# Three layer norms finished on GpSimd in place of VectorE, in a two-layer gated cross-attention kernel with mixture of experts

## The chip, the cores and the metric

One core of a Trainium2 chip runs the kernel. The metric is the device time of one execution in microseconds, as the median of several runs. The engines are TensorE (PE in the profile, its weight loads PEld), VectorE (DVE), ScalarE (ACT), GpSimd (POOL) and SyncE (SP). Each engine takes its instructions in program order; engines wait for each other on semaphores that the kernel sets by hand.

## The reference

Two sequences of 1024 tokens (x, 256 features, float32) go through four residual steps, each on the layer norm of the current x. The layer norm subtracts the mean of a row and divides by the root of its variance plus 1e-5; it has no weights.

```python
x = x + tanh(g_xattn[0]) * xattn0(layernorm(x), ctx, mask)     # 16 heads, softmax over 154 context tokens
x = x + tanh(g_ffn[0])   * ffn0(layernorm(x))                  # dense silu FFN + product-key experts
x = x + tanh(g_xattn[1]) * xattn1(layernorm(x), ctx, mask)     # tanh(txt + feat + b) . w for each pair, softmax, gate
x = x + tanh(g_ffn[1])   * moe(layernorm(x))                   # 8 experts, the best 2 for each token
```

## The kernel before

The 2048 tokens are 16 tiles of 128 rows. x stays in SBUF. For each tile the "front" computes the attention of layer 0, the FFN of layer 0 and the projected features of layer 1's attention. The tanh of layer 1's attention (16 units by 78 steps of 128x512, L606 on ScalarE) and its weighted sum (L1513 on TensorE, called rows here) run after that, unit by unit; from the fifth tile on they are woven into the front of a later tile.

The front is software-pipelined over three tiles. In step i it finishes the FFN of tile i, does the attention of tile j = i + 1 and begins the attention of tile l = i + 2. A hand-written order stands in a function `front` of each engine. There is a first loop of four steps (i = 0 to 3) without tanh work, where ScalarE makes some copies that VectorE makes later; then fused loops for i = 4 to 13; then step 14, without an attention norm, and step 15, without a new tile. A prologue does the attention of tile 0 and the norms for FFN 0 and attention 1.

In each step there are three layer norms: of tile j before its FFN (names with f_), of tile l before its attention (a_), and of tile i before layer 1's features (n_). Each runs like this:

- VectorE takes mean and variance (`ffn_norm`, `att_norm`, `last_norm`; the last instruction, L869, L800, L883, adds epsilon).
- GpSimd raises the variance to the power -1/2 (`rstd_f` L509, `rstd_a` L505, `rstd_n` L513) on 128x1.
- VectorE subtracts the mean and multiplies by that in one instruction on 128x256 (`ffn_xn` L873, `att_xn` L804, in `last_xn` L890). `last_xn` also saves mean and scale of the tile (L888, L889) for later.
- TensorE transposes the result (`ffn_turn` L1438, `att_turn` L1366, `last_turn` L1444), and VectorE copies it from PSUM (L877, L808, L894).

Around these, TensorE's queue in a step ends with: the transposes of the FFN's weights in two parts (`ffn_w`, L1485) with rows between, `ffn_turn(j)`, `att_turn(l)`, `ffn_out(i, 0)` (L1491), `ffn_pq(j)` (L1451), `ffn_out(i, 1)` (L1491), rows, `att_q(l)` (L1373), `ffn_sims(j)` (L1464), rows, `last_turn(i)`, `att_scores(l, 0)` (L1384), rows, `ffn_feat(i)` (L1499), rows. VectorE's queue has, in the same stretch: `ffn_norm(j)`, `att_norm(l)`, copy of the first weights (L1006), `ffn_xn(j)`, `att_xn(l)`, copy of the second (L1006), `ffn_xn_t(j)`, `att_xn_t(l)`, `ffn_pq(j)` (L898), `ffn_add(i)` (L1011), `last_norm(i)`, `att_q(l)` (L813), `last_xn(i)`, `ffn_best(j)` (from L907), and on with the large products of the FFN (4096 wide, L954, L959, L967).

GpSimd's queue in a step is `rstd_f(j)`, `rstd_a(l)`, `rstd_n(i)`, nothing else. Its scatters by indirect DMA (L538) come after all steps.

Of the kernel before, what the change touches and what calls it, by code (L numbers as in the profile page):

```python
# [7 lines left out]
ALU = mybir.AluOpType  # L8
# [7 lines left out]
P = 128  # L16
B, S, D = 2, 1024, 256
# [31 lines left out]
def build(nc, t, out):  # L49

    ctx = ExitStack()
    with ctx:
# [11 lines left out]
        def sem(name):  # L64
            return ctx.enter_context(nc.semaphore(name))


        x = words(NT * D).rearrange("p (i d) -> p i d", i=NT)
# [66 lines left out]
        a_xn = words(D)  # L135
        a_xn_t = words(D).rearrange("p (c n) -> p c n", c=DC)
        a_bn = words(6)
        a_stat = words(2)
        a_var = words(1)
        a_rstd = words(1)  # L140
# [11 lines left out]
        n_xn = words(D)  # L152
        n_xn_t = words(D).rearrange("p (c n) -> p c n", c=DC)
        n_bn = words(6)
        n_stat = words(2)
        n_var = words(1)
        n_rstd = words(1)

        f_xn = words(D)
# [94 lines left out]
        zeroed = sem("zeroed")  # L254

        a_var_ready = sem("a_var_ready")
        a_rstd_ready = sem("a_rstd_ready")
        a_xn_ready = sem("a_xn_ready")
        a_turned = sem("a_turned")
# [15 lines left out]
        a_step = sem("a_step")  # L275

        f_var_ready = sem("f_var_ready")
        f_rstd_ready = sem("f_rstd_ready")
        f_xn_ready = sem("f_xn_ready")
        f_turned = sem("f_turned")  # L280
# [18 lines left out]
        feat_made = sem("feat_made")  # L299
        f_step = sem("f_step")  # L300
        n_var_ready = sem("n_var_ready")
        n_rstd_ready = sem("n_rstd_ready")
        n_xn_ready = sem("n_xn_ready")
        n_turned = sem("n_turned")
# [184 lines left out]
        @block.gpsimd  # L489
        def _(pool):  # L490
            pool.memset(v_main[:, :, :, :], 0.0)
            pool.memset(v_short[:, :, :, :], 0.0)
            pool.memset(v_rest[:, :, :, :], 0.0)
            pool.memset(neg_half, -0.5)
            pool.memset(ones3, 1.0)
            pool.iota(steps128, [[P, NT]], base=0, channel_multiplier=0, allow_small_or_imprecise_dtypes=True)
            pool.iota(tile_no, [[1, MOE_TILES]], base=0, channel_multiplier=0, allow_small_or_imprecise_dtypes=True)
            pool.memset(zero_rows, 0.0)
            pool.iota(iota16, [[1, NX]], base=0, channel_multiplier=0,
                      allow_small_or_imprecise_dtypes=True).then_inc(ones_set, 1)  # L500


            def rstd_a(i):
                pool.wait_ge(a_var_ready, i + 1)
                nc.gpsimd.tensor_tensor(a_rstd, a_var, neg_half[:, 0:1], ALU.pow).then_inc(a_rstd_ready, 1)  # L505

            def rstd_f(i):
                pool.wait_ge(f_var_ready, i + 1)
                nc.gpsimd.tensor_tensor(f_rstd, f_var, neg_half[:, 0:1], ALU.pow).then_inc(f_rstd_ready, 1)  # L509

            def rstd_n(i):
                pool.wait_ge(n_var_ready, i + 1)
                nc.gpsimd.tensor_tensor(n_rstd, n_var, neg_half[:, 0:1], ALU.pow).then_inc(n_rstd_ready, 1)  # L513

            def front(i, one=True, two=True):
                if one:
                    rstd_f(i + 1)
                if two:
                    rstd_a(i + 2)
                rstd_n(i)  # L520

            rstd_a(0)
            rstd_f(0)
            rstd_a(1)
            with pool.Fori(0, NT - 2) as i:
                front(i)
            front(NT - 2, two=False)
            front(NT - 1, one=False, two=False)
            pool.wait_ge(zeroed, 16)
            for u in range(UNITS):  # L530
                pool.wait_ge(var4_ready, u + 1)
                nc.gpsimd.tensor_tensor(rstd4, var4, neg_half, ALU.pow).then_inc(rstd4_ready, 1)

                pool.wait_ge(slots_ready, u + 1)
                for m in range(NTU):
                    for k in range(2):
                        at = k * NT + u * NTU + m
                        pool.indirect_dma_start(out=rows_d, out_offset=bass.IndirectOffsetOnAxis(ap=slots[:, at:at + 1].bitcast(U32), axis=0),  # L538
                                                in_=rows4[u][:, m, :], in_offset=None).then_inc(scattered, 16)
            pool.wait_ge(scattered, 16 * 2 * NT)  # L540
            pool.wait_ge(out_slots_ready, 1)
            pool.wait_ge(y_stored, 16 * MOE_TILES + 16)
            for n in range(NT):
                for k in range(2):
                    at = k * NT + n
                    pool.indirect_dma_start(out=back[:, n, k, :], out_offset=None, in_=outs_d,
                                            in_offset=bass.IndirectOffsetOnAxis(ap=slots_out[:, at:at + 1].bitcast(U32), axis=0)).then_inc(gathered[n // 4], 16)
# [130 lines left out]
        def _(dve):  # L678
# [113 lines left out]
            def row_of(i):  # L792
                return x[:, i, :] if isinstance(i, int) else x[:, bass.ds(i, 1), :].rearrange("p i d -> p (i d)")
# [5 lines left out]
                att_link(i, 2, nc.vector.bn_aggr(a_stat, a_bn))  # L799
                nc.vector.tensor_scalar(a_var, a_stat[:, 1:2], EPS, None, ALU.add).then_inc(a_var_ready, 1)  # L800

            def att_xn(i):
                dve.wait_ge(a_rstd_ready, i + 1)
                nc.vector.tensor_scalar(a_xn, row_of(i), a_stat[:, 0:1], a_rstd, ALU.subtract, ALU.mult).then_inc(a_xn_ready, 1)  # L804

            def att_xn_t(i):
                dve.wait_ge(a_turned, i + 1)
                nc.vector.tensor_copy(a_xn_t[:, :, :].rearrange("p c n -> p (c n)"), pa[:, 0, 0:D]).then_inc(a_xn_t_ready, 1)  # L808
# [59 lines left out]
                first_link(i, 2, nc.vector.bn_aggr(f_stat, f_bn))  # L868
                nc.vector.tensor_scalar(f_var, f_stat[:, 1:2], EPS, None, ALU.add).then_inc(f_var_ready, 1)  # L869

            def ffn_xn(i):
                dve.wait_ge(f_rstd_ready, i + 1)
                nc.vector.tensor_scalar(f_xn, row_of(i), f_stat[:, 0:1], f_rstd, ALU.subtract, ALU.mult).then_inc(f_xn_ready, 1)  # L873

            def ffn_xn_t(i):
                dve.wait_ge(f_turned, i + 1)
                nc.vector.tensor_copy(f_xn_t[:, :, :].rearrange("p c n -> p (c n)"), pf[:, 1, 0:D]).then_inc(f_xn_t_ready, 1)  # L877
# [7 lines left out]
            def last_xn(i):  # L885
                dve.wait_ge(n_rstd_ready, i + 1)
                at = slice(i, i + 1) if isinstance(i, int) else bass.ds(i, 1)
                nc.vector.tensor_copy(mean3[:, at], n_stat[:, 0:1])  # L888
                nc.vector.tensor_copy(rstd3[:, at], n_rstd)  # L889
                nc.vector.tensor_scalar(n_xn, row_of(i), n_stat[:, 0:1], n_rstd, ALU.subtract, ALU.mult).then_inc(n_xn_ready, 1)  # L890

            def last_xn_t(i):
                dve.wait_ge(n_turned, i + 1)
# [130 lines left out]

            def attention(i):
                att_norm(i)
                att_xn(i)
                att_xn_t(i)
                att_q(i)
                layer1_setup()  # L1030
                att_shift(i, 0)
                att_shift(i, 1)
                att_scale(i)
                att_att_t(i)
                att_add(i)

            def front(i, u, one=True, two=True, copies=True):

                j, l = i + 1, i + 2
                if one:
                    att_shift(j, 0)
                ffn_picked(i)
                ffn_up(i)
                ffn_columns(i)
                if one:
                    att_shift(j, 1)
                ffn_gated(i)
                if one and copies:  # L1050
                    att_prob_t(j, 0)
                    att_prob_t(j, 1)
                ffn_weigh(i, 0)
                if one and copies:
                    att_prob_t(j, 2)
                ffn_weigh(i, 1)
                if one and copies:
                    att_prob_t(j, 3)
                ffn_silu(i, 2)
                if one and copies:  # L1060
                    att_prob_t(j, 4)
                ffn_silu(i, 0)
                if one and copies:
                    att_o(j)
                ffn_silu(i, 1)
                if one:
                    att_scale(j)
                ffn_sum(i, 0)
                if one:
                    att_att_t(j)  # L1070
                ffn_sum(i, 1)
                if one:
                    att_add(j)
                    ffn_norm(j)
                if two:
                    att_norm(l)
                if copies:
                    ffn_w_t(i, 0)
                if one:
                    ffn_xn(j)  # L1080
                if two:
                    att_xn(l)
                if copies:
                    ffn_w_t(i, 1)
                if one:
                    ffn_xn_t(j)
                if two:
                    att_xn_t(l)
                if one and copies:
                    ffn_pq(j)  # L1090
                ffn_add(i)
                last_norm(i)
                if two:
                    att_q(l)
                last_xn(i)
                if one:
                    ffn_best(j)
                last_xn_t(i)
                if one:
                    ffn_limits(j)  # L1100
                ffn_feat(i, u)
                if one:
                    ffn_rows(j)
# [2 lines left out]
            take_mask(1)  # L1106
            ffn_norm(0)
            att_norm(1)
            ffn_xn(0)
            att_xn(1)  # L1110
            ffn_xn_t(0)
            att_xn_t(1)
            att_q(1)
# [651 lines left out]
```

## Time and profile before

| | |
|---|---|
| median of 3 runs | 1771.93 us (1771.59 to 1772.19) |
| span of the profiled execution | 1764.4 us |
| VectorE busy | 1107.4 us, 63% |
| TensorE busy | 1327.4 us, 75% |
| ScalarE busy | 964.4 us, 55% |
| GpSimd busy | 97.1 us, 6% |

The profile gives the span from the first to the last instruction; the time of a run is 7.5 us longer, which lies around the span. The page's slices are 44.1 us each, each digit the busy share in tenths. The steps of the front run from about 64 to 1095 us, the rest of layer 1's attention to about 1340 us, then the experts.

### The profile page before, as it was taken

Reading aid. Unit: us, or ns where it says so; the run is one execution under the profiler, and the core shown is the slowest. Engines: PE = TensorE matmul, PEld = TensorE weight load, DVE = VectorE, ACT = ScalarE, POOL = GpSimd, SP = SyncE. Lnnn points to the kernel's source line nnn. Section 1 sums busy time; section 2 is a strip of 40 time slices with the busy share of each in tenths; the row PEclk is TensorE's granted clock in tenths of the full one; section 3 lists DMA queues with packets and bytes.
Section 4 is the critical chain, followed back from the end, with each engine's and each line's share of the span. In section 5 each row is a group of like instructions: output and inputs, shape, how many; then the busy total and the mean of one; then the engine's idle time right before and its main releaser. Section 6 shows DMA issues by size and latency. Waiting matters only on the chain.

```text
span 1764.4 us, 25585 instructions
## 1 busy us (share of the span) xinstructions
PE 1327.4 (75%) x8027; PEld 711.2 (40%) x8028; DVE 1107.4 (63%) x2416; ACT 964.4 (55%) x1454; POOL 97.1 (6%) x129
## 2 busy tenths in 40 slices
PE   4565666787887887887878876767735999999970
PEld 2343544543443443443444432111012565566540
DVE  3589779789889889889988985444043222222213
ACT  0122122598798789789789899999921011011100
POOL 0000000000000000000000000111101000000006
PEclk8677677799999999999999998777667999999995
DMA  6910000000000000000000000900001000000004
GB/s 208 362 65 0 0 0 0 1 1 2 2 2 2 10 3 1 2 2 0 10 3 0 3 3 12 389 17 27 26 9 40 31 28 28 30 31 28 27 30 134
DMA packets 47319, 69.08 MB, mean 39 GB/s; under 512 B 6706, under 2 KB 40103, under 8 KB 44700
## 3 DMA queue, kind: packets, MB, share of 16 engines
q1 hardware_dynamic: 44188, 59.95, 9.8%
q0 software_dynamic: 3072, 8.39, 1.5%
q8 instruction: 31, 0.51, 0.1%
q14 instruction: 28, 0.23, 0.0%
HBM read 38.53 MB, written 29.68 MB: 39 GB/s over the span
## 4 chain that ended last, share of the span: by engine, by line
PE 32%; ACT 24%; issue 22%; DVE 17%; ACTq 1%; POOL 1%; DMA 1%; SPq 1%; DVEq 0%; POOLq 0%
ACT arena L606 22%; PE pa L1676 8%; PE pa L1691 8%; PE pr L1513 3%; PE pf L1491 2%; DVE arena L959 2%; PE pf L1683 2%; DVE arena L954 2%; ACT arena L576 2%; DVE arena L820 2%; PE pa L1677 1%; PE pf L1451 1%; DVE arena L823 1%; DVE arena L1330 1%; PE pf L1471 1%
## 5 line engine op out<-in xcount | busy, mean ns | idle before, releaser
L606 ACT ACTIVATE arena<-arena 128x512 f32<-128x512 f32 x1248 | 775.3, 708 | 55.3 <-PE pr L1513 36.3
L1513 PE MATMUL pr<-arena 128*32 128x512 f32 x2496 | 374.8, 672 | 146.4 <-ACT arena L606 143.0
L675 ACT ACTIVATE arena<-pa 128x1024 f32<-128x1024 f32 x39 | 39.9, 1024 | 329.8 <-PE pa L1677 329.8
L1513 PEld LDWEIGHTS pr<-arena 128*32 128x32 f32 x2496 | 59.2, 113 | 329.7 <-ACT arena L606 279.0
L1676 PE MATMUL pa<-arena 128*128 x312 | 152.8, 612 | 0.8 <-DVE arena L1302 0.6
L1691 PE MATMUL pa<-arena 128*128 x624 | 141.9, 379 | 0.5 <-DVE arena L1307 0.5
L557 ACT ACTIVATE arena<-arena 128x1232 f32<-128x1232 f32 x32 | 39.4, 1230 | 164.7 <-DVE arena L823 164.7
L1691 PEld LDWEIGHTS pa<-arena 128*128 128x128 f32 x624 | 115.0, 189 | 16.0 <-issue 0.9
L1302 DVE COPY arena<-pf 128x256 f32<-128x256 f32 x39 | 16.6, 425 | 154.1 <-PE pf L1668 154.1
L1312 DVE COPY arena<-pa 128x256 f32<-128x256 f32 x39 | 16.6, 425 | 134.8 <-PE pa L1693 134.8
L1471 PE MATMUL pf<-arena 128*128 128x512 f32 x128 | 81.3, 793 | 15.5 <-DVE arena L903 15.5
L992 DVE SCALAR_TENSOR_TENSOR arena<-arena 128x2048 f32<-128x2048 f32 x32 | 72.8, 2286 | 2.3 <-ACT arena L576 1.8
L1676 PEld LDWEIGHTS pa<-arena 128*128 128x128 f32 x312 | 53.3, 191 | 48.3 <-issue 48.3
L981 DVE TENSOR_TENSOR arena<-arena,pf 128x2048 f32<-128x2048 f32 x32 | 72.5, 2278 | 0.0
L967 DVE TENSOR_TENSOR arena<-arena 128x4096 f32<-128x4096 f32 x16 | 70.8, 4425 | 0.6
L959 DVE TENSOR_TENSOR arena<-arena 128x4096 f32<-128x4096 f32 x16 | 70.7, 4417 | 0.0
L954 DVE TENSOR_TENSOR arena<-arena 128x4096 f32<-128x4096 f32 x16 | 70.6, 4415 | 0.0
L1458 PEld LDWEIGHTS pf<-arena 128*128 128x128 f32 x512 | 65.0, 209 | 9.3 <-issue 9.2
L1458 PE MATMUL pf<-arena 128*128 128x128 f32 x512 | 67.1, 294 | 0.0
L1491 PE MATMUL pf<-arena 128*128 128x256 f32 x256 | 64.6, 398 | 0.0
L576 ACT ACTIVATE arena<-arena 128x2048 f32<-128x2048 f32 x32 | 59.5, 1898 | 1.8 <-DVE arena L981 1.8
L1476 PE MATMUL pf<-arena 128*128 128x256 f32 x256 | 59.3, 383 | 0.0
(265 smaller groups left out, 1847.3 us busy)
## 6 DMA issues: line engine op xcount, KB each, us to landing
rows_d<-arena SPq DMA_DIRECT2D x1, 16512.0 KB, 51.9
arena<-in_w SPq DMA_DIRECT2D x16, 1024.0 KB, 20.7
arena<-rows_d SPq DMA_DIRECT2D x39, 128.0 KB, 2.0
outs_d<-arena SPq DMA_DIRECT2D x39, 128.0 KB, 1.7
arena<-in_x SPq DMA_DIRECT2D x2, 1024.0 KB, 11.4
out<-arena SPq DMA_DIRECT2D x4, 512.0 KB
rho_d<-arena SPq DMA_DIRECT2D x64, 20.0 KB
arena<-rho_d SPq DMA_DIRECT2D x4, 320.0 KB, 3.1
```

Source lines behind the costliest of these rows:

```text
L576: nc.scalar.activation(big2[:, h], big1[:, h], ACT.Tanh, scale=0.5).then_inc(u_tanh, 1)
L606: nc.scalar.activation(ring[:, k % RING, :], feat_t[:, u, c, :], ACT.Tanh, bias=col).then_inc(h_ready, 1)
L954: ffn_link(i, 12, nc.vector.tensor_tensor(b4, sc[:, PH:2 * PH, :].unsqueeze(2).broadcast_to([P, PH, NX, NK]), t16_.unsqueeze(3).broadcast_ ...
L959: nc.vector.tensor_tensor(b4, b4, e_in[:, :, 16:80].unsqueeze(2).broadcast_to([P, PH, NX, NK]), ALU.mult)
L981: nc.vector.tensor_tensor(bh, bh, pf_flat[:, 0:NE].unsqueeze(1).broadcast_to([P, 2, NE]), ALU.mult).then_inc(u_ready, 1)
L992: v = nc.vector.scalar_tensor_tensor(big1[:, h], big2[:, h], 1.0, big1[:, h], ALU.add, ALU.mult)
L1458: v = mm(pf_flat[:, f * P:(f + 1) * P], w_up[:, k, f * P:(f + 1) * P], f_xn_t[:, k, :], start=k == 0, stop=k == 1)
L1471: v = mm(pf[:, n, :], f_xn_t[:, k, :], de[:, k, n * 512:(n + 1) * 512], start=k == 0, stop=k == 1)
L1491: v = mm(pf[:, 2, 0:D], big2[:, e * P:(e + 1) * P], ue[:, e, :], start=False, stop=e == NE // P - 1)
L1513: v = mm(pr[32 * j:32 * j + 32, :], window[:, c, 31 - r:63 - r], ring[:, kk % RING, :], start=r == 0 and c == 0, stop=last)
L1676: mm(pa[:, n, :], row_t[:, k * P:(k + 1) * P], w1[:, bass.ds((e * DC + k) * FF + n * 512, 512)], start=k == 0, stop=False)
L1691: mm(pa[:, 2, 0:D], hid_t[:, f * P:(f + 1) * P], w2[:, bass.ds((e * FC + f) * D, D)], start=f == 0, stop=False)
```

## The change

The subtraction of the mean and the multiplication by the scale of the three norms move from VectorE to GpSimd. What was one instruction with two operations on VectorE becomes two instructions on GpSimd, the second waiting on a new semaphore for the first; the mean and the scale are broadcast along the row. GpSimd's order stays f, a, n, each norm whole before the next one. VectorE loses `ffn_xn`, `att_xn` and the last line of `last_xn`; it still saves mean and scale for layer 1. TensorE is unchanged and waits on the same semaphores.

```diff
+            def row_of(i):
+                return x[:, i, :] if isinstance(i, int) else x[:, bass.ds(i, 1), :].rearrange("p i d -> p (i d)")
+
             def rstd_a(i):
                 pool.wait_ge(a_var_ready, i + 1)
                 nc.gpsimd.tensor_tensor(a_rstd, a_var, neg_half[:, 0:1], ALU.pow).then_inc(a_rstd_ready, 1)
+                nc.gpsimd.tensor_tensor(a_xn, row_of(i), a_stat[:, 0:1].broadcast_to([P, D]), ALU.subtract).then_inc(a_centred, 1)
+                pool.wait_ge(a_rstd_ready, i + 1)
+                pool.wait_ge(a_centred, i + 1)
+                nc.gpsimd.tensor_tensor(a_xn, a_xn, a_rstd.broadcast_to([P, D]), ALU.mult).then_inc(a_xn_ready, 1)
...
-            def att_xn(i):
-                dve.wait_ge(a_rstd_ready, i + 1)
-                nc.vector.tensor_scalar(a_xn, row_of(i), a_stat[:, 0:1], a_rstd, ALU.subtract, ALU.mult).then_inc(a_xn_ready, 1)
...
             def last_xn(i):
...
                 nc.vector.tensor_copy(rstd3[:, at], n_rstd)
-                nc.vector.tensor_scalar(n_xn, row_of(i), n_stat[:, 0:1], n_rstd, ALU.subtract, ALU.mult).then_inc(n_xn_ready, 1)
```

`rstd_f` and `rstd_n` change as `rstd_a` does, `ffn_xn` goes as `att_xn` does, and the calls of `ffn_xn` and `att_xn` in the prologue and in VectorE's `front` are gone.

## Rows read from the trace of the kernel before

**Rows 1.** The page: busy shares, and the 40 slices of VectorE and ScalarE.

```profile
PE 1327.4 (75%) x8027; PEld 711.2 (40%) x8028; DVE 1107.4 (63%) x2416; ACT 964.4 (55%) x1454; POOL 97.1 (6%) x129
...
DVE  3589779789889889889988985444043222222213
ACT  0122122598798789789789899999921011011100
```

**Rows 2.** Chain that ended last, one fused tile: start, us on it, instruction.

```profile
703.92 0.22 PE pa L1366 x2
...
711.52 0.13 DVE arena L813
```

**Rows 3.** Timeline of VectorE, same tile: start, us, instruction, [idle before <-releaser].

```profile
707.70 0.69 DVE L898 COPY arena<-pf 128x512 f32<-128x512 f32 x1 [2.60 <-PE pf L1451]
...
712.16 0.41 DVE L890 TENSOR_SCALAR arena<-arena 128x256 f32 x1
712.49 0.68 DVE L907 COPY arena<-pf 128x512 f32<-128x512 f32 x1
```

**Rows 4.** Timeline of GpSimd, the same stretch.

```profile
701.34 0.55 POOL L509 TENSOR_TENSOR arena<-arena 128x1 f32<-128x1 f32 x1 [54.72 <-DVE arena L869]
...
710.99 0.55 POOL L513 TENSOR_TENSOR arena<-arena 128x1 f32<-128x1 f32 x1 [8.30 <-DVE arena L883]
766.27 0.55 POOL L509 TENSOR_TENSOR arena<-arena 128x1 f32<-128x1 f32 x1 [54.73 <-DVE arena L869]
```

**Rows 5.** GpSimd's groups: shapes, count | busy us, mean ns | idle before.

```profile
L532 POOL TENSOR_TENSOR arena<-arena 128x4 f32<-128x4 f32 x4 | 4.1, 1037 | 123.7 <-DVE arena L1174 123.7
L493 POOL MEMSET arena<- 128x1024 f32 x1 | 1.0, 957 | 0.0
...
L498 POOL MEMSET arena<- 128x256 f32 x1 | 0.3, 312 | 0.0
```

**Rows 6.** Timeline of TensorE, the same fused tile.

```profile
703.76 0.38 PE L1366 MATMUL pa<-arena 128*128 128x128 f32 x2
703.98 1.90 PE L1491 MATMUL pf<-arena 128*128 128x256 f32 x8
...
713.30 0.44 PE L1444 MATMUL pf<-arena 128*128 128x128 f32 x2
...
717.49 1.16 PE L1499 MATMUL pf<-arena 128*128 128x128 f32 x8 [1.40 <-DVE arena L894]
```

**Rows 7.** Timelines of the first loop: TensorE, VectorE and GpSimd.

```profile
249.01 3.26 PE L1491 MATMUL pf<-arena 128*128 128x256 f32 x8
...
310.80 0.69 PE L1366 MATMUL pa<-arena 128*128 128x128 f32 x2 [0.17 <-DVE arena L804]
...
255.94 0.48 DVE L1011 SCALAR_TENSOR_TENSOR arena<-pf,arena 128x256 f32 x1 [6.26 <-PE pf L1491]
...
308.84 0.55 POOL L509 TENSOR_TENSOR arena<-arena 128x1 f32<-128x1 f32 x1 [50.92 <-DVE arena L869]
309.65 0.65 POOL L505 TENSOR_TENSOR arena<-arena 128x1 f32<-128x1 f32 x1 [0.26 <-DVE arena L800]
```

**Rows 8.** Timelines of TensorE and GpSimd, prologue and last tile.

```profile
31.27 0.41 PE L1366 MATMUL pa<-arena 128*128 128x128 f32 x2 [1.70 <-DVE arena L804]
...
65.92 0.69 PE L1366 MATMUL pa<-arena 128*128 128x128 f32 x2
...
1092.14 0.44 PE L1444 MATMUL pf<-arena 128*128 128x128 f32 x2 [0.80 <-DVE arena L890]
...
30.10 0.58 POOL L505 TENSOR_TENSOR arena<-arena 128x1 f32<-128x1 f32 x1 [25.82 <-DVE arena L800]
63.99 0.57 POOL L509 TENSOR_TENSOR arena<-arena 128x1 f32<-128x1 f32 x1 [33.32 <-DVE arena L869]
```

**Rows 9.** Windows: the first loop and the fused tiles, busy us by engine, granted clock.

```profile
122.72:308.84 186.12, 118.08 (x733) 86.87 (x732) 156.07 (x319) 39.62 (x48) 5.25 (x9) 0.75 0.00 0
375.79:961.61 585.82, 474.58 (x3600) 244.64 (x3592) 522.47 (x1045) 502.08 (x765) 14.87 (x28) 0.98 0.01 3
```

More of the change, by code:

```diff
@@ L256, in build @@
         a_var_ready = sem("a_var_ready")
+        a_centred = sem("a_centred")
         a_rstd_ready = sem("a_rstd_ready")
@@ L277, in build @@
         f_var_ready = sem("f_var_ready")
+        f_centred = sem("f_centred")
         f_rstd_ready = sem("f_rstd_ready")
@@ L301, in build @@
         n_var_ready = sem("n_var_ready")
+        n_centred = sem("n_centred")
         n_rstd_ready = sem("n_rstd_ready")
@@ L509, in rstd_f @@
                 nc.gpsimd.tensor_tensor(f_rstd, f_var, neg_half[:, 0:1], ALU.pow).then_inc(f_rstd_ready, 1)
+                nc.gpsimd.tensor_tensor(f_xn, row_of(i), f_stat[:, 0:1].broadcast_to([P, D]), ALU.subtract).then_inc(f_centred, 1)
+                pool.wait_ge(f_rstd_ready, i + 1)
+                pool.wait_ge(f_centred, i + 1)
+                nc.gpsimd.tensor_tensor(f_xn, f_xn, f_rstd.broadcast_to([P, D]), ALU.mult).then_inc(f_xn_ready, 1)
             def rstd_n(i):
@@ L513, in rstd_n @@
                 nc.gpsimd.tensor_tensor(n_rstd, n_var, neg_half[:, 0:1], ALU.pow).then_inc(n_rstd_ready, 1)
+                nc.gpsimd.tensor_tensor(n_xn, row_of(i), n_stat[:, 0:1].broadcast_to([P, D]), ALU.subtract).then_inc(n_centred, 1)
+                pool.wait_ge(n_rstd_ready, i + 1)
+                pool.wait_ge(n_centred, i + 1)
+                nc.gpsimd.tensor_tensor(n_xn, n_xn, n_rstd.broadcast_to([P, D]), ALU.mult).then_inc(n_xn_ready, 1)
             def front(i, one=True, two=True):
@@ L869, in ffn_norm @@
                 nc.vector.tensor_scalar(f_var, f_stat[:, 1:2], EPS, None, ALU.add).then_inc(f_var_ready, 1)
-            def ffn_xn(i):
-                dve.wait_ge(f_rstd_ready, i + 1)
-                nc.vector.tensor_scalar(f_xn, row_of(i), f_stat[:, 0:1], f_rstd, ALU.subtract, ALU.mult).then_inc(f_xn_ready, 1)
             def ffn_xn_t(i):
@@ L1026, in attention @@
                 att_norm(i)
-                att_xn(i)
                 att_xn_t(i)
@@ L1078, in front @@
                     ffn_w_t(i, 0)
[L1079 to L1082, printed above, removed]
                 if copies:
@@ L1108, in _ @@
             att_norm(1)
-            ffn_xn(0)
-            att_xn(1)
             ffn_xn_t(0)
```

## The prediction, made before the changed kernel was run

> **What bounds the kernel now.** I read the page's busy shares and slices first [rows 1]. VectorE has the fullest slices of the front part (slices 3 to 23, some 100 to 1030 us), and ScalarE joins it from slice 8 on. GpSimd is busy for 6% of the span. Moving work from the fullest engine to the emptiest looks free, so the question is what waits for the moved work. A busy share doesn't say that; the chain of waits does.
>
> In the chain of one fused tile [rows 2] the transpose of the attention input on TensorE (L1366, 703.92) is followed up to 711.52, where VectorE's L813 takes over. Between the two TensorE works through its queue with no gap: ffn_out, ffn_pq, the second ffn_out, rows and att_q. So the transpose that consumes a_xn lies on the chain, with 7.6 us of other work queued behind it. Meanwhile VectorE waits, 2.60 us at L898 alone [rows 3]. Its instructions L873 and L804, which normalise f and a, lie ahead of such waits. The third, L890, lies where VectorE itself is the chain.
>
> From L813 on VectorE works with next to no gap until the variance of the next tile, which releases GpSimd's pow at 766.27. The tiles follow each other 64.93 us apart (701.34 to 766.27) [rows 4]. ScalarE's slices stand at 7 to 9 tenths in the fused part [rows 1]: nearly as full as VectorE, with a little room.
>
> **The change part by part.** Removed from VectorE per tile: L873, L804, L890. What one costs in a packed queue is its spacing, not its duration of 0.41 us: L890 starts at 712.16 and the next instruction at 712.49 [rows 3], 0.33 us. L890's 0.33 us is a true gain of each tile. The other two gain nothing, as VectorE only reaches its wait for TensorE earlier.
>
> Added on GpSimd per norm: a subtraction and a multiplication, 128x256 f32 each, the second waiting for the first. The trace of before shows no such operation. Nearest rows: the same kind of instruction, pow, takes 0.55 us on 128x1 [rows 4] and 1.04 on 128x4 [rows 5], so 0.16 us per element of pow and 0.39 fixed. Memsets of 128x256 and 128x1024 take 0.31 and 0.96 us [rows 5], so 0.84 ns per element written and 0.10 fixed. Call s the duration of one added operation. Lower end: no faster than a memset of the same size, 0.31 us. Upper end: the fixed 0.39 plus two reads and a write, one after another, at 0.84 ns each: 0.39 + 256 x 2.5 ns = 1.03 us. With the fixed 0.39 and one transfer it is 0.61. I take s = 0.75, an estimate: nearer the upper end, as the kind of instruction is the same, but below the middle of 0.61 and 1.03, as part of the 0.39 may belong to pow.
>
> The Trainium skill (GPSIMD Engine Reference, section 3.1) gives about 2.6 cycles of 1.2 GHz per element for a two-input operation, and its section 4.1 advises VectorE for elementwise work. For 256 elements that is an estimate of 0.55 us plus a fixed part; with 0.10 to 0.39 fixed, the sum below would come to 1795 to 1813 us. No run here shows it yet.
>
> Where it lies: GpSimd does the FFN norm of tile j completely before the attention norm of tile l. From the start of pow f to a_xn at TensorE: pow 0.55, s, a semaphore to itself 0.1, s, pow 0.55, s, 0.1, s, and 0.1 to TensorE, that is 1.4 + 4s. The 0.1 are estimates: in the first loop pow a ends at 310.30 and L1366 starts at 310.80 [rows 7], which holds an instruction like L890 (0.41) and two such hops. The FFN input is ready after 0.75 + 2s, which TensorE hardly notices in a fused tile. The attention input decides, and TensorE's queue stands behind it.
>
> Fused tiles with all three norms (10, i = 4 to 13): pow f starts at 701.34 [rows 4], so a_xn arrives at 702.74 + 4s; TensorE came to L1366 at 703.76 [rows 6]. Delay 4s - 1.02, less 0.33 for L890: 4s - 1.35. As everything from L1366 to the next pow f is one chain (TensorE to 711.52, then VectorE to 766.27), the delay adds to every period. With s = 0.75: +1.65 us.
>
> First loop (4 tiles, i = 0 to 3): pow f starts at 308.84 and L1366 came at 310.80, held there already by VectorE's L804 [rows 7]. Delay 4s - 0.56, less 0.33: 4s - 0.89, with s = 0.75 +2.11 us. Here VectorE waits 6.26 us for TensorE's L1491 [rows 7], so the queue behind the transpose is on the chain too.
>
> Prologue [rows 8]: tile 0's attention input was at TensorE at 31.27; its pow ended at 30.68, so now at 30.88 + 2s: 2s - 0.39. Before the first loop (FFN 0, attention 1) pow f began at 63.99 and L1366 at 65.92: 65.39 + 4s, so 4s - 0.53. Together +3.6 us.
>
> The third norm is wanted at L1444. In a fused tile that came at 713.30 [rows 6]; pow n starts at 710.99 [rows 4], so n_xn is now ready at 711.74 + 2s = 713.24: just hidden by att_q, the FFN's sims and rows on TensorE. With that cover gone (s = 0.9) 0.2 us fall on what follows it, whose first taker on VectorE comes some 10 us later. The last tile has no such work: L1444 came at 1092.14, held by L890 [rows 8] 0.41 us long: pow n ended some 0.62 us before. Now two operations and two hops stand there, so 2s - 0.42, +1.08 us. Tile 14 has no attention norm to wait for and only gains its 0.33.
>
> The means and scales saved at L888 and L889 still wait only for pow, which stands ahead of the new work. GpSimd issues no DMA in this part; its scatters come after it, so nothing else is queued there.
>
> Sum: 10(4s - 1.35) + 4(4s - 0.89) + (2s - 0.39) + (4s - 0.53) + (2s - 0.42) - 0.33 = 64s - 18.7. With s = 0.75: 48 - 18.7 = +29.3 us. The profiled span is 1764.4 us; the median of the runs is 7.5 above it, which lies outside the span and stays. 1764.4 + 29.3 + 7.5 = 1801.2, forecast 1801.
>
> **The rivals.**
> 1. Nothing measurable: the added operations are as short as the memset (s = 0.31) or overlap on GpSimd. Then 64 x 0.31 - 18.7 = +1.1 us, 1773. For it: the fixed part of GpSimd's short memsets is 0.10. Against: two operands read, and a dependent second step.
> 2. Faster: the freed VectorE time counts in full and the transposes are not late. That needs 1.4 + 4s below 2.42 us in a fused tile, so s below 0.26, and gives at most 3 x 0.33 us in 16 tiles: -16 us, 1756. Against: VectorE's wait at L898 [rows 3] shows where two of the three freed slots lead.
> 3. Slower still, the clock: TensorE now idles some 2 us before L1366. In the first loop, where its idle stretches are long, the granted clock is 0.75, against 0.98 in the fused tiles [rows 9], and the first eight ffn_out matmuls (L1491) take 3.26 us [rows 7] against 1.90 [rows 6]. If each fused tile falls to the lower clock there, 10 x 1.36 = 13.6 us more: 1815. Against: the gap of 1.40 us at L1499 in the same tile [rows 6].
> 4. Contention or a dearer operation: pow a takes 0.65 us in the first loop [rows 7], where VectorE's L873 runs beside it, and pow 0.55 in the fused tiles [rows 4]. Were each of the 64 added operations 0.10 longer, +6.4 us: 1808; at the upper end s = 1.03 the sum is +47, 1819.
>
> **How the numbers follow.** Forecast (s between 0.53 and 0.95): 0.68, its time 1801, 1787 to 1814 by those s. Rivals 3 and 4 beyond it: 0.22 (1814 to 1825). Rival 1: 0.06. Rival 2: 0.04. The range starts at the forecast's lower end and reaches up past the clock's 1815, short of the dearest operation: 1787 to 1817. About 0.2% (3.5 us) is what a measurement of this kernel can tell from no change: slower 0.91, same 0.06, faster 0.03.
>
> **What would show it.** In the changed profile: GpSimd's two new instructions with 0.6 to 0.95 us each, TensorE idle some 2 us before L1366's transposes with GpSimd as the releaser and nearly none before L1438's; fused tiles about 66.6 us apart; no wait of note at L1444 in fused tiles. It is wrong if the operations take below 0.35 us, if TensorE doesn't wait there, or if it waits and the period stays at 64.9 (then ScalarE, not this chain, set it).

## The result, and the profile after

| | before | changed |
|---|---|---|
| median | 1771.76 us (4 runs, 1769.52 to 1772.19) | 1798.49 us (4 runs, 1796.63 to 1799.54) |
| ratio | | 1.0153, 95% interval 1.0139 to 1.0167 |
| span of the profiled execution | 1764.4 us | 1794.7 us |
| VectorE busy | 1107.4 us | 1093.7 us |
| GpSimd busy | 97.1 us | 153.6 us |

The change makes the kernel 26.7 us slower: 1801 was forecast, 1787 to 1817 the range. VectorE lost 13.7 us of work, and next to nothing of that is seen in the time. The profiled execution of the kernel before was a short one: the spans of its 48 other runs on record are 1766.2 to 1772.1 us, and a run's time lies 1.8 to 3.1 us above its span, so that most of the 7.5 us that the prediction put around the span is this difference, and the two profiles lie 30.3 us apart where the medians lie 26.7. The page of the changed kernel, busy shares and the slices of the two engines that looked full, against [rows 1]:

```profile
PE 1330.4 (74%) x8027; PEld 711.9 (40%) x8028; DVE 1093.7 (61%) x2368; ACT 964.4 (54%) x1454; POOL 153.6 (9%) x225
...
DVE  3579779689889789889889886444133222222213
ACT  0122022498798798798798799999930101111000
```

What the new operations cost: GpSimd's groups by line (shapes, count | busy us, mean ns | idle before), against [rows 5].

```profile
L520 POOL TENSOR_TENSOR arena<-arena 128x256 f32<-128x256 f32 x16 | 9.8, 615 | 0.0
L523 POOL TENSOR_TENSOR arena<-arena 128x256 f32<-128x256 f32 x16 | 9.8, 614 | 2.3
```

s, the duration of one added operation, is 0.61 us, not 0.75; subtraction (L520) and multiplication (L523) take the same. In the timeline of GpSimd in a fused tile (start, us, instruction; the tile whose pow f started at 701.34 in [rows 4]) one sees their order:

```profile
720.86 0.55 POOL L519 TENSOR_TENSOR arena<-arena 128x1 f32<-128x1 f32 x1 [53.31 <-DVE arena L883]
721.37 0.61 POOL L520 TENSOR_TENSOR arena<-arena 128x256 f32<-128x256 f32 x1
722.13 0.61 POOL L523 TENSOR_TENSOR arena<-arena 128x256 f32<-128x256 f32 x1
722.70 0.55 POOL L511 TENSOR_TENSOR arena<-arena 128x1 f32<-128x1 f32 x1
723.22 0.61 POOL L512 TENSOR_TENSOR arena<-arena 128x256 f32<-128x256 f32 x1
723.98 0.61 POOL L515 TENSOR_TENSOR arena<-arena 128x256 f32<-128x256 f32 x1
...
787.14 0.55 POOL L519 TENSOR_TENSOR arena<-arena 128x1 f32<-128x1 f32 x1 [53.32 <-DVE arena L883]
```

Independent operations follow each other after 0.52 (pow) and 0.57 us, a little less than their durations; from a subtraction to the multiplication that waits for it it is 0.76. The tiles are now 66.28 us apart (720.86 to 787.14) instead of 64.93. TensorE in that tile, against [rows 2] and [rows 6]:

```profile
723.07 0.38 PE L1440 MATMUL pf<-arena 128*128 128x128 f32 x2
724.64 0.44 PE L1368 MATMUL pa<-arena 128*128 128x128 f32 x2 [1.20 <-POOL arena L515]
724.91 1.90 PE L1493 MATMUL pf<-arena 128*128 128x256 f32 x8
...
732.25 1.06 PE L1466 MATMUL pf<-arena 128*128 128x128 f32 x8
...
734.24 0.44 PE L1446 MATMUL pf<-arena 128*128 128x128 f32 x2
```

The FFN transpose (L1440) has no wait, the attention transpose (L1368) waits 1.20 us for GpSimd, and the third norm's transpose (L1446) has none. L1368 starts 3.78 us after pow f; in the kernel before it was 703.76 - 701.34 = 2.42. These 1.36 us are the whole of the tile's 1.35.

In the first loop the same TensorE lines read otherwise (tile i = 2, pow f at 253.56; against [rows 7]):

```profile
255.51 0.56 PE L1440 MATMUL pf<-arena 128*128 128x128 f32 x2 [1.82 <-POOL arena L523]
257.35 0.69 PE L1368 MATMUL pa<-arena 128*128 128x128 f32 x2 [1.28 <-POOL arena L515]
257.83 3.62 PE L1493 MATMUL pf<-arena 128*128 128x256 f32 x8
261.25 2.56 PE L1453 MATMUL pf<-arena 128*128 128x128 f32 x16
...
265.38 1.05 PE L1375 MATMUL pa<-arena 128*128 128x128 f32 x8
```

Here the FFN transpose waits as well, and the work behind the stall is itself slower: from L1368 to L1375 8.03 us. In the kernel before the same tile has 7.09, from L1366 to L1373:

```profile
248.53 0.69 PE L1366 MATMUL pa<-arena 128*128 128x128 f32 x2 [0.17 <-DVE arena L804]
...
255.62 1.05 PE L1373 MATMUL pa<-arena 128*128 128x128 f32 x8
```

In all four tiles of the first loop this stretch takes 7.8 to 8.1 us in the changed kernel, at a granted clock of 0.67 to 0.70; in the kernel before it takes 5.5, 7.9, 7.1 and 6.7 us, at 1.00, 0.69, 0.77 and 0.82.

From one pow f to the next, summed over the profiles before and after: the four tiles of the first loop +9.8 us (3.77, 1.57, 2.47, 1.98), the ten from i = 4 to 13 +14.9, seven of them between 1.35 and 1.39. The prologue's interval from pow f to the loop's first adds 1.8, the last two tiles up to the last pow n 1.3, and the first pow f came 0.2 us earlier. (From the first pow a to it the changed kernel takes 1.9 us longer, but its profiled execution came to that pow a 2.1 us earlier.) At the last norm of the front (pow n 1090.97 before, 1118.60 now) the changed kernel is 27.6 us behind. The last transpose, L1446, then starts 1.94 us after pow n instead of 1.17, another 0.8.

### The profile page after: what moved, and what is told of

It is laid out like the page before. It is cut to its first block, busy times and chain, and to the rows that moved or that the text cites. A ratio compares the mean times of both kernels' runs of the same rounds, so it can differ in the third digit from the quotient of the medians.

```text
span 1794.7 us, 25709 instructions
## 1 busy us (share of the span) xinstructions
PE 1330.4 (74%) x8027; PEld 711.9 (40%) x8028; DVE 1093.7 (61%) x2368; ACT 964.4 (54%) x1454; POOL 153.6 (9%) x225
## 4 chain that ended last, share of the span: by engine, by line
issue 49%; PE 25%; ACT 14%; POOL 6%; DVE 4%; DMA 1%; SPq 1%; POOLq 0%; DVEq 0%
ACT arena L624 13%; PE pa L1678 8%; PE pa L1693 8%; PE pf L1685 2%; POOL arena L564 2%; PE pa L1679 1%; PE pr L1515 1%; PE pf L1670 1%; PE pf L1493 1%; POOL arena L512 1%; POOL arena L515 1%; POOL arena L520 0%; POOL arena L511 0%; POOL arena L528 0%; PE pa L1695 0%
## 5 line engine op out<-in xcount | busy, mean ns | idle before, releaser
L1473 PE MATMUL pf<-arena 128*128 128x512 f32 x128 | 76.9, 755 | 13.9 <-DVE arena L912 13.9
L519 POOL TENSOR_TENSOR arena<-arena 128x1 f32<-128x1 f32 x16 | 8.8, 551 | 826.4 <-DVE arena L883 826.4
L1493 PE MATMUL pf<-arena 128*128 128x256 f32 x256 | 69.1, 418 | 0.0
L1460 PEld LDWEIGHTS pf<-arena 128*128 128x128 f32 x512 | 61.1, 199 | 9.3 <-issue 9.2
L564 POOL DMA_INDIRECT arena<-outs_d,arena x32 | 31.0, 969 | 388.0 <-DMA outs_d<-arena 378.5
L1460 PE MATMUL pf<-arena 128*128 128x128 f32 x512 | 63.2, 283 | 0.0
```

Of the source, the lines that this page charges most:

```text
L1460: v = mm(pf_flat[:, f * P:(f + 1) * P], w_up[:, k, f * P:(f + 1) * P], f_xn_t[:, k, :], start=k == 0, stop=k == 1)
L1473: v = mm(pf[:, n, :], f_xn_t[:, k, :], de[:, k, n * 512:(n + 1) * 512], start=k == 0, stop=k == 1)
L1493: v = mm(pf[:, 2, 0:D], big2[:, e * P:(e + 1) * P], ue[:, e, :], start=False, stop=e == NE // P - 1)
```

## Experiments

The theory that was to be tested: the cost is the lateness of the attention transpose, because TensorE's queue and then VectorE's stand behind it. Its rivals: each norm moved costs a share for GpSimd's slowness or contention, wherever it stands; or another engine sets the period. The edits stand against the kernel before for the first three, and against the changed one where a line says so. Each run stands beside runs of the kernel before on its own chip.

**One norm alone.** Three kernels move one norm each, as the diff of the change does for it, and leave the others on VectorE. Here f_only; a_only and n_only are made likewise.

```diff
+                nc.gpsimd.tensor_tensor(f_xn, row_of(i), f_stat[:, 0:1].broadcast_to([P, D]), ALU.subtract).then_inc(f_centred, 1)
...
+                nc.gpsimd.tensor_tensor(f_xn, f_xn, f_rstd.broadcast_to([P, D]), ALU.mult).then_inc(f_xn_ready, 1)
...
-                if one:
-                    ffn_xn(j)
```

> Only the FFN norm is finished on GpSimd; the attention norm and the third norm stay on VectorE as before. Chain theory (the attention transpose L1366 decides, TensorE's queue stands behind it): the FFN input itself is ready 1.94 us after pow f starts (0.52 + 0.76 + 0.61 + hop), before TensorE gets there in a fused tile (2.20); but pow a is now queued behind the two new operations, ends 2.4 us after pow f starts instead of 1.35, and VectorE's 0.41 us follow: L1366 at 2.95 instead of 2.42 in fused tiles (+0.5 x 10), and 2.95 instead of 1.96 in the first loop (+1.0 x 4), +1.0 in the prologue: +10 us, 1782. Rival (every norm moved costs a third of the 26.7, by GpSimd's slowness or contention, wherever it stands): +9 us as well, but then TensorE shows its wait at the FFN transpose, not at the attention transpose. Rival (VectorE's freed time counts): 1767.

Measured: 1787.46 us, ratio 1.0087 (1.0073 to 1.0101). TensorE in a fused tile of this kernel:

```profile
714.29 0.38 PE L1443 MATMUL pf<-arena 128*128 128x128 f32 x2
714.98 0.44 PE L1371 MATMUL pa<-arena 128*128 128x128 f32 x2 [0.31 <-DVE arena L812]
```

The wait is at the attention transpose, for VectorE, though the attention norm wasn't moved: pow a had started 1.85 us after pow f, behind the two new operations. The fused tile with this pattern takes +0.53 us (646.62 to 712.08, 65.46), as expected. The total is some 5 us more than expected: four of the ten fused intervals are 2.2 to 2.6 us longer than before. In one of these, aligned with its predecessor, VectorE's instructions hold the same distances up to its wait for L1436, where TensorE's 128x256 matmuls take 1.99 us instead of 1.13. The windows of that stretch (us, busy by engine, then the granted clock):

```profile
836.00:838.00 2.00, 1.44 (x10) 0.36 (x10) 1.89 (x3) 2.00 (x4) 0.00 (x0) 1.00 0.00 0
838.00:840.00 2.00, 1.19 (x8) 0.16 (x8) 1.97 (x3) 2.00 (x5) 0.00 (x0) 0.74 0.00 0
840.00:842.00 2.00, 2.00 (x7) 1.17 (x4) 0.80 (x2) 2.00 (x4) 0.00 (x0) 0.50 0.00 0
842.00:844.00 2.00, 2.00 (x14) 0.58 (x12) 1.18 (x4) 2.00 (x4) 0.00 (x0) 0.91 0.00 0
```

The granted clock falls to half for some 3 us, in a tile whose neighbours don't show it. The kernel before has one such tile too (i = 6, where the same matmuls take 1.89 us).

> Only the attention norm is finished on GpSimd; the FFN norm and the third norm stay on VectorE. Chain theory: pow a ends 1.32 us after pow f starts, then 0.76 + 0.61 + hop: a_xn at 2.74 against 2.42 before in fused tiles (+0.32 x 10), against 1.96 in the first loop (+0.78 x 4), +1.7 in the prologue: +8 us, 1780. With f_only's +10 that is less than the 26.7 of the whole, since the two wait for each other on GpSimd only when both are there. Rival (a third each): +9 us and additive. Rival (VectorE's freed time counts): 1767.

Measured: 1784.88 us, ratio 1.0066 (1.0053 to 1.0080). The attention transpose waits 0.16 us for GpSimd in a fused tile, and these tiles take +0.38 (expected 0.32). The first loop takes +7.0 instead of 3.1, which is 3.9 of the 5 us by which the total is larger than expected; the stalls there are dealt with below.

> Only the third norm is finished on GpSimd. Chain theory as the changed kernel's trace corrects it: L890's 0.33 us is a gain of 0.33 in each of the 4 tiles of the first loop, but in a fused tile only about 0.08, because the next instruction (the copy of the similarities) then waits for TensorE's L1464; the last tile loses about 0.8: -0.8 - 1.3 + 0.8, so 1770 to 1771, no difference to be measured. As predicted blind (0.33 in every tile): -4 us, 1768. Rival (a third each): +9 us, 1781.

Measured: 1768.80 us, ratio 0.9988 (0.9979 to 0.9997): -3.2 us, at the edge of what can be told, and no cost; 1770 to 1771 was expected, and the total alone would fit the 1768 of the blind prediction better. The tiles decide: in the undisturbed fused ones the interval changes by -0.03 to -0.08 us, as the corrected number had it and not by the -0.33 of the prediction. VectorE shows why:

```profile
711.95 0.14 DVE L897 COPY arena<-arena 128x1 f32 x1
712.26 0.69 DVE L914 COPY arena<-pf 128x512 f32<-128x512 f32 x1 [0.16 <-PE pf L1471]
```

With L890 gone the copy behind it waits for TensorE's similarity matmuls. Most of L890 had filled a wait. In the first loop the gain is there: from L1380 to the next pow f three of its tiles take 0.3 us less than in the kernel before.

In fused tiles the three single norms cost 0.53 + 0.38 - 0.06 = 0.85 us; together they cost 1.35. The rest is the f norm and the a norm queueing on one engine.

**The same GpSimd work, off the path.** Against the changed kernel, TensorE's attention transpose goes behind ffn_pq (and VectorE's copy of it behind the pq copy); GpSimd's instructions and their order stay.

```diff
                 if one:
                     ffn_turn(j)
-                if two:
-                    att_turn(l)
                 ffn_out(i, 0)
                 if one:
                     ffn_pq(j)
+                if two:
+                    att_turn(l)
```

> The changed kernel, all three norms on GpSimd, with one thing moved: TensorE transposes the attention input after ffn_pq instead of before ffn_out, and VectorE copies it after the pq copy. GpSimd is exactly as slow as in the changed kernel. Chain theory: GpSimd's 3.78 us are then covered by ffn_out and ffn_pq (about 3.6 us) and the fused tiles fall back to 64.9 us; the first loop's TensorE then waits for the FFN input only, and its clock there recovers; 1770 to 1775. Rival (contention between GpSimd and VectorE, or a dearer operation): stays at 1798, as the work and its place on GpSimd are the same.

Measured: 1773.24 us, ratio 1.0007 (0.9998 to 1.0016): 25 us below the changed kernel, with GpSimd as slow as before; the next run shows that some 6 of these are the late transpose's own. GpSimd's last operation before the attention transpose, which ends at 708.78:

```profile
708.17 0.61 POOL L515 TENSOR_TENSOR arena<-arena 128x256 f32<-128x256 f32 x1
```

TensorE in the same tile:

```profile
707.26 0.38 PE L1440 MATMUL pf<-arena 128*128 128x128 f32 x2
707.48 1.90 PE L1493 MATMUL pf<-arena 128*128 128x256 f32 x8
709.22 1.95 PE L1453 MATMUL pf<-arena 128*128 128x128 f32 x16
711.00 0.38 PE L1368 MATMUL pa<-arena 128*128 128x128 f32 x2
```

The transpose now comes 2.2 us after its input. The undisturbed fused tiles are 0.05 to 0.09 us shorter than in the kernel before. The recovery of the clock that was expected in the first loop did not come: the FFN transpose waits there, and the first eight matmuls of ffn_out take 3.20 to 3.62 us in its four tiles. Tile i = 2:

```profile
252.40 0.69 PE L1440 MATMUL pf<-arena 128*128 128x128 f32 x2 [1.35 <-POOL arena L523]
252.88 3.62 PE L1493 MATMUL pf<-arena 128*128 128x256 f32 x8
```

> Control for turn_late: the kernel before, norms on VectorE, with the attention transpose and its copy moved behind ffn_pq. Chain theory: in fused tiles TensorE worked without a gap from L1366 to L1373, so moving one instruction within that stretch changes nothing; in the first loop the wait of 0.17 to 0.4 us before L1366 goes: 0 to -2 us, 1770 to 1772. Rival (the late transpose is a gain of its own, which hid a loss in turn_late): 1765 or below.

Measured: 1765.50 us, ratio 0.9960 (0.9947 to 0.9973), -6.3 us. In the profile the fused tiles are unchanged (+0.03 us in ten), and the first loop gives 3.4 us: the attention transpose no longer waits there (0.9 us in the four tiles before), and the other 2.5 lie in the matmuls from the FFN transpose to L1373. The spans of the two profiles differ by 2.8 us (1764.4 and 1761.6); where the rest of the 6.3 lies stays open. So the late transpose is a gain of its own, larger than expected, and turn_late's level with the kernel before hides that the norms on GpSimd still cost 7.7 us against this control, instead of 26.7. In the profiles 4.7 of that lie in the first loop (+1.3 against -3.4): there the FFN transpose itself comes late (the 1.35 us of wait for GpSimd shown above), and ffn_out stands behind it.

**More and less of one cost.** Against the changed kernel: one more subtraction for the attention norm, into a tile nobody reads.

```diff
+                nc.gpsimd.tensor_tensor(a_more, row_of(i), a_stat[:, 0:1].broadcast_to([P, D]), ALU.subtract)
                 nc.gpsimd.tensor_tensor(a_xn, row_of(i), a_stat[:, 0:1].broadcast_to([P, D]), ALU.subtract).then_inc(a_centred, 1)
```

> The changed kernel with one more 128x256 subtraction for the attention norm on GpSimd, written to a tile that nobody reads; a doubled cost at one place. Chain theory: each such operation takes a place of 0.57 us ahead of a_xn, and L1366 and all behind it come 0.57 later: fused tiles 66.28 + 0.57 = 66.85 us apart, 16 tiles with it + 9 us on the changed kernel's 1798.5: 1807 to 1808. Rival (another engine, ScalarE, sets the tiles' period once the transpose is late, or the stall is partly slack): less than half of that, below 1803.

Measured: 1807.82 us, ratio 1.0207 (1.0191 to 1.0222), 9.3 above the changed kernel. Fused tiles are 66.87 us apart, and L1370, the transpose, waits longer by as much:

```profile
728.95 0.44 PE L1370 MATMUL pa<-arena 128*128 128x128 f32 x2 [1.78 <-POOL arena L517]
```

In the fused tiles the 0.57 us put ahead of a_xn are paid in full (66.87 against 66.28). In the first loop they are hardly paid: L1370 starts 0.58 us later there, but the stretch behind it takes 7.4 to 7.5 us instead of 7.8 to 8.1, at a granted clock of 0.73 to 0.74 instead of 0.67 to 0.70, and the four tiles together are only 0.3 us longer; why stays open. So the total met the 9 us expected partly by luck: in two fused tiles (i = 9 and 13) the first eight matmuls of ffn_out took 3.54 and 3.58 us instead of 1.90, as in one of the changed kernel's. Then the same instructions interleaved, so that none waits for the one just ahead of it (pow f, subtract f, pow a, subtract a, and then):

```diff
+            def rstd_both(j, l):
...
+                pool.wait_ge(f_centred, j + 1)
+                nc.gpsimd.tensor_tensor(f_xn, f_xn, f_rstd.broadcast_to([P, D]), ALU.mult).then_inc(f_xn_ready, 1)
+                pool.wait_ge(a_centred, l + 1)
+                nc.gpsimd.tensor_tensor(a_xn, a_xn, a_rstd.broadcast_to([P, D]), ALU.mult).then_inc(a_xn_ready, 1)
```

> The changed kernel with the same instructions on GpSimd in another order: pow f, subtract f, pow a, subtract a, multiply f, multiply a, so that no instruction waits for the one just ahead of it. The trace of the changed kernel has 0.76 us from a subtraction to its multiplication and 0.57 between independent ones. Chain theory: a_xn at 0.52 + 0.57 + 0.52 + 0.57 + 0.57 + 0.61 + hop = 3.41 us after pow f starts instead of 3.78, so 0.37 us less in each of 15 tiles, 66.28 to 65.9 in the fused ones, 1793; f_xn comes 0.86 later and costs nothing more, as the attention transpose is later still. Rival (the f norm decides, or the number of operations alone does): no gain or a loss, 1798 or above.

Measured: 1792.62 us, ratio 1.0113 (1.0098 to 1.0127), 5.9 below the changed kernel. The attention transpose (L1381) starts 3.42 us after pow f, where 3.41 was expected. What TensorE waits for is now the FFN transpose (L1453), 0.57 us ahead of it, which was not expected; the later of the two still sets the tile.

```profile
719.85 0.44 PE L1453 MATMUL pf<-arena 128*128 128x128 f32 x2 [0.48 <-POOL arena L542]
720.42 0.44 PE L1381 MATMUL pa<-arena 128*128 128x128 f32 x2
```

**The clock in the first loop.** Against the changed kernel, in the first loop only, filler matmuls on TensorE where it would wait for GpSimd; first two at each place, then one.

```diff
+            def fill(n):
+                for _ in range(n):
+                    mm(pa[:, 3, :], ident, de[:, 0, 0:512], start=True, stop=True)
...
+                if not tanh:
+                    fill(2)
                 if one:
                     ffn_turn(j)
+                if not tanh:
+                    fill(2)
                 if two:
                     att_turn(l)
```

> The changed kernel with filler matmuls on TensorE in the first loop only (i = 0 to 3): two of 128x512 f32 ahead of the FFN transpose and two ahead of the attention transpose, into a bank that nobody reads, while TensorE would stand idle for GpSimd (1.4 to 1.8 and 1.2 to 1.3 us). The fused tiles are untouched. Clock theory: in the first loop the stall costs more than its length, because the granted clock of the following stretch is 0.68 to 0.70 in the changed kernel against 0.79 to 1.00 in the kernel before, 8.0 us from L1368 to L1375 against 5.5 to 7.1. With TensorE kept busy over the stall that stretch goes back to 5.5 to 7: 1 to 2 us less in each of 4 tiles, 1791 to 1795. Rival (the clock hangs on the longer idle time of 7 us earlier in the tile, or the extra time is not the clock's): no gain, or up to 2 us more where the fillers outlast the wait: 1798 to 1801.

Measured: 1796.60 us, ratio 1.0138 (1.0123 to 1.0154), not to be told from the changed kernel. (The expectation has the stretch of the kernel before at 5.5 to 7.1 us and a clock of 0.79 to 1.00; with all four tiles it is 5.5 to 7.9 and 0.69 to 1.00.) At tile i = 2 the stretch from L1368 to L1375 fell from 8.03 to 5.47 us, but the fillers took 3.62 and 2.40 us, outlasted the waits, and L1368 came 2.7 us later (6.46 instead of 3.79 us after pow f). The first half of the expectation held, the second didn't; hence the next.

> As the run with two fillers, but one 128x512 matmul ahead of each of the two transposes in the first loop, as two took 3.62 and 2.40 us and outlasted the waits of 1.4 to 1.8 and 1.2 us. In the run with two the stretch from L1368 to L1375 went from 8.03 to 5.47 us, but L1368 came some 2.5 us later. Clock theory: one filler (some 1.8 us at the low clock, 0.9 at the high one) about fits the wait, and most of the 2.5 us stays as a gain: 4 x 1 to 2 us, 1791 to 1795. Rival (one filler is too little activity for the higher clock): the stretch stays at 8 us and the time at 1798 or above.

Measured: 1789.82 us, ratio 1.0109 (1.0092 to 1.0126), some 8 us below the changed kernel by work that computes nothing, and a little below the range expected. The stretch takes 5.5 to 6.1 us in all four tiles. Tile i = 2:

```profile
254.57 0.44 PE L1440 MATMUL pf<-arena 128*128 128x128 f32 x2 [0.95 <-POOL arena L523]
254.84 1.02 PE L1537 MATMUL pa<-arena 128*128 128x512 f32 x2
256.41 0.44 PE L1368 MATMUL pa<-arena 128*128 128x128 f32 x2 [0.54 <-POOL arena L515]
256.68 1.90 PE L1493 MATMUL pf<-arena 128*128 128x256 f32 x8
```

The windows over L1368 to the end of the second ffn_out, of the changed kernel and then of this one:

```profile
257.30:265.40 8.10, 8.05 (x35) 7.11 (x36) 0.42 (x1) 0.59 (x1) 0.00 (x0) 0.68 0.00 0
```

```profile
256.40:261.90 5.50, 5.49 (x34) 5.08 (x35) 0.42 (x1) 0.59 (x1) 0.00 (x0) 1.00 0.00 0
```

The same matmuls at a granted clock of 0.68 (between the levels of 1.2 and 2.4 GHz) and at 1.00. The first loop as a whole takes +3.8 us over the kernel before instead of +9.8. Not all of these 6 us belong to the change, since the stretch was long in three tiles of the kernel before, so that the fillers also gain what that one had lost already. The rows part the 9.8 us of the change: in the four tiles L1368 starts 7.3 us later (3.79 us after pow f instead of 1.96), the stretch from it to L1375 takes 4.6 us longer, and what follows takes 2.1 us less (0.3 in each of three tiles, L890's gain, and 1.2 in the fourth). How much of the 4.6 is the new stall's is not shown exactly: n_only, whose waits at these transposes are those of the kernel before, has a stretch of 8.3 us in one tile too, and a_twice shows that a later start and a slower stretch don't simply add.

One tile, i = 7, shows it in the fused part too: its interval to the next pow f grew by 3.44 instead of 1.35.

```profile
589.97 0.52 PE L1368 MATMUL pa<-arena 128*128 128x128 f32 x2 [1.41 <-POOL arena L515]
590.29 3.54 PE L1493 MATMUL pf<-arena 128*128 128x256 f32 x8
```

Among the fused tiles of the four kernels in which the attention transpose waits 1.1 to 1.8 us there (changed, a_twice, fill, fill_one), 4 of 40 have these matmuls at 3.5 to 3.6 us; in the 90 of the others, with shorter waits or none, none has.

**A version better than both.** The third norm alone on GpSimd, with the late transpose:

> The third norm alone on GpSimd and the late transpose together, a candidate better than both kernels. Chain theory: the third norm's -0.06 in fused tiles and -0.33 in the first loop, plus the late transpose's 0 to -2: 1766 to 1769. Rival (nothing adds up below the 0.2% that can be told): 1769 to 1772.

Measured: 1763.87 us, ratio 0.9954 (0.9941 to 0.9966), below the range expected; the first loop gives 5.0 us. Beside before_late (0.9960) the third norm adds nothing that can be told. And with eight filler matmuls in the first loop's long wait ahead of the attention output's transpose:

```diff
                 if one:
                     att_o(j)
                 rows(44, 48)
+                if not tanh:
+                    fill(8)
                 if one:
                     att_out(j)
```

> The best so far (third norm on GpSimd, late attention transpose) with eight filler matmuls of 128x512 f32 in each tile of the first loop, in TensorE's wait of some 7 us ahead of the attention output's transpose (granted clock 0.50 there now). Clock theory: the stretch after it, in which TensorE is the chain (the two weight transposes up to the query product), runs at the high clock: about 1 to 2 us less in each of 4 tiles, 1756 to 1760. Rival: the fillers outlast the wait or the clock doesn't follow: 1764 or above.

Measured: 1759.97 us, ratio 0.9934 (0.9921 to 0.9948), the fastest here. The window over three of the first loop's four tiles, against the first of [rows 9]:

```profile
122.70:308.00 185.30, 137.38 (x809) 95.61 (x808) 156.77 (x323) 40.34 (x49) 10.04 (x17) 0.85 0.00 0
```

The granted clock there is 0.85 instead of 0.75, and the four tiles take 9.0 us less than in the kernel before, 4.0 less than in n_late. The stretch behind follows only in part: the first eight matmuls of ffn_out take 1.90 us in two of the tiles and still 3.4 to 3.5 in the other two.

## Why the prediction was right, and where it wasn't

The direction, the mechanism and the size of the sum held; four of its terms did not, and they partly cancel, so that the closeness of the sum (29.3 us forecast, 26.7 measured) is in part luck. Term by term, forecast and then measured in the two profiles (30.3 us apart): fused tiles 16.5 and 14.9, first loop 8.4 and 9.8, prologue 3.6 and 3.7, last two tiles 0.75 and 2.1.

- **That the attention transpose decides**: shown. It waits 1.20 us in the changed kernel, waits 0.58 more when one more subtraction stands ahead of it, and when the transpose alone is moved the fused tiles fall back to their old length, and the whole loss from 26.7 to 7.7 us against the control with the same move. In fused tiles the FFN transpose has no wait, as predicted; the prediction treated the f norm only as time ahead of the a norm, and f_only shows that to be its cost there.
- **"I take s = 0.75"**: too large. It measured 0.61, the value with the fixed 0.39 and one transfer. With 0.614 the sum 64s - 18.7 gives 20.6 us, 1792.5, so this term was 8.7 us too high, and the others together 6 us too low. The term 1.4 + 4s was otherwise sound: 3.84 us by it, 3.78 measured; each operation starts 0.03 to 0.04 before the end of the one ahead, and the self-wait costs 0.15 and not 0.1. The Trainium skill (GPSIMD Engine Reference, section 3.1) would have it at 0.55 us plus a fixed part, an estimate from its figure per element; the trace agrees, with a fixed part of 0.06, well below the 0.39 taken from pow.
- **"L890's 0.33 us is a true gain of each tile"**: wrong in the fused tiles. The copy behind it then waits for the similarity matmuls, and the gain is 0.03 to 0.08. This step missed by some 2.6 us in ten tiles. In the first loop the gain is there.
- **The first loop at 4s - 0.89**: too small once s is right (1.55 a tile, 6.2 in all; 9.8 measured). What was left out is the clock: the prediction had it as rival 3, for the fused tiles, where it came true in one of ten. In the first loop the stretch behind the stall ran at 0.67 to 0.70 in all four tiles, and it took 4.6 us longer than in the kernel before. fill_one shows the cause: with TensorE kept busy over the waits the stretch takes 5.5 to 6.1 us. Part of the 4.6 may belong to this execution alone, as n_only's long tile shows.
- **The last tiles**: the norm of the last tile came out: L1446 waits 1.56 us for GpSimd and is 0.8 later after pow n, and 2s - 0.42 is 0.81. Tile 14 did not: -0.33 predicted, +1.3 measured. There the granted clock is 0.76 over 7 us from the feature matmuls (L1501) on, where the kernel before has 1.00, and L1501 takes 1.97 us instead of 1.16; what set that off stays open.
- **Rivals 1 and 2** needed s of 0.31 or below 0.26. **Rival 4** (contention): the operations take 0.61 us everywhere, so it is out. Nor do VectorE's instructions grow beside them: the copies of the weights take 691 ns before and after.

Up to the last tile's transpose the front accounts for 28.4 us of the 30.3 between the two profiles. The other 1.9 lie behind it, in code that the change doesn't touch; their cause stays open. The drops of the clock in single fused tiles (f_only) come at other places than the new stall, and what sets them off stays open.

## What to carry to other kernels

Before moving work to an idle engine, look for who consumes its result and what is queued behind that consumer: here 7.6 us of unrelated matmuls stood behind one transpose, so the 1.36 us by which the idle engine brought its input later were paid in full in the undisturbed fused tiles, while the busy engine's freed time ended in waits. If the consumer can be issued later, the slow engine can cost next to nothing (in the fused tiles here; 7.7 us remained in the whole kernel), and that move can be worth making without the other, so measure it alone as well. An instruction on the busiest engine is only a gain if the one behind it is ready earlier; look at what releases it.

## What the runs showed of the hardware

- Two-input float32 operations of 128x256 on GpSimd take 0.61 us, subtraction and multiplication alike, and follow each other 0.57 us apart; a dependent one starts 0.76 us after its predecessor.
- A stall of TensorE of 1 to 2 us can cost more than its length: in the first loop 8.03 us for a stretch that takes 5.5 when one 128x512 matmul fills each of the two waits ahead of it. The granted clock is 0.68 there without the fillers and 1.00 with them. The Trainium skill (TensorE: Matmul & The Clock Gate, Part 1, What's actually happening) says that the lower clock is the default and that TensorE's own activity lifts it; the runs with fillers agree.
